# A post-norm attention and gated feed-forward layer on one core: two groups of four sequences replaced by four chunks that run through all stages, with a written order for each engine

### What does this kernel compute?

```
q, k, v = u @ Wq.T + bq, u @ Wk.T + bk, u @ Wv.T + bv         # per feature, along time l = 256
k  = causal_conv(k, ssm_k_kernel) + ssm_k_D * k                # by FFT of length 2*l, per feature
kv = k[16 heads, 8] x v[16 heads, 8]                           # outer product per head and position
y  = causal_conv(kv, ssm_kernel) + kv * D                      # per head
y  = (q * y).sum(axis=1)                                       # 8 x 8 -> 8 per head
x  = layernorm(u + y @ Wo.T + bo)
h  = silu(x @ w1.T * s1) * (x @ w2.T * s2)                     # 128 -> 512
h  = gelu(h @ h1.T * t1); h = gelu(h @ h2.T * t2)              # 512 -> 512, twice
x  = layernorm(x + h @ w3.T * s3)                              # 512 -> 128
```

### What does the change do?

The unit of the attention becomes the chunk of the feed-forward network: 4 tiles of one time block. Chunks 0 and 1 are now the first time block of sequences 0 to 3 and 4 to 7, chunks 2 and 3 the second. Every stage runs by chunk. `head` takes two heads at once (a pair), 512 columns as before: for chunks 0 and 1 one matmul of 256 columns per head, for chunks 2 and 3 two, the second with the products of the first time block, which are kept (`kv0`). The keys' convolution is done with 256-point transforms of 128 positions: `fwd` and `inv` are two plain fp32 matmuls of 512 columns for a chunk. The block before reaches chunks 2 and 3 by a second set of products (`mulx`) that POOL adds (`addx`). All 16 `qkv` tiles are plain fp32. The splits of x, k, `ys` and of the transform matrices go away. `toep` moves from DVE to POOL, the addition of `bo` to x (`xbo`) from POOL to DVE. The weights and `toep` are loaded in four pieces each. Each engine has its own list (`PE_ORDER`, `DVE_ORDER`, `ACT_ORDER`, `POOL_ORDER`), and the PSUM bank of a step is written behind `@`.

```diff
+HALF = 2
+CT = BATCH // HALF
+CHUNKS = LB * HALF
+TILES = CHUNKS * CT
+CW = CT * P
+PAIRS = H // 2
+PW = 2 * NH
+HEADW = CT * NH * NH
...
+PE_ORDER = """
+    qkv 0 @0; qkv 1 @1; spec @2; qkv 2 @3; qkv 3 @4; qkv 4 @5; qkv 5 @6; fwd 0 0 @7; qkv 6 @0; fwd 0 1 @1; qkv 7
...
-        tok = sb("tok", [P, TILES, 3, P])
-        k2 = sb("k2", [P, G, TPG, P])
+        tok = sb("tok", [P, CHUNKS, 3, CW])
+        k2 = sb("k2", [P, 2, CW])
...
+        kv0b = sb("kv0b", [P, PAIRS, 2 * HEADW])
+        kv1 = sb("kv1", [P, KVR, 2 * HEADW])
...
+                full(sp, ("fwd", c, 0))
+                full(sp, ("fwd", c, 1))
+                sp.dma_start(tiles(c), a["x"][c]).then_inc(loaded[f"x{c}"], 16)
...
+                if s[0] == "add":
+                    _, c, r = s
+                    pool.wait_ge(mul_ready, max(nth["mul", c, 2 * r], nth["mul", c, 2 * r + 1]))
+                    t = prod[c % 2]
+                    g.tensor_tensor(t[:, 2 * r, :], t[:, 2 * r, :], t[:, 2 * r + 1, :],
+                                    ALU.add if r else ALU.subtract).then_inc(add_ready, 1)
...
+                elif s[0] == "addx":
+
+                    _, c, r, term = s
+                    t = xs[c % 2][:, 2 * r, :]
+                    if term == 0:
+                        pool.wait_ge(mulx_ready, max(nth["mulx", c - HALF, 2 * r], nth["mulx", c - HALF, 2 * r + 1]))
+                        other = xs[c % 2][:, 2 * r + 1, :]
+                    else:
+                        pool.wait_ge(addx_ready, nth["addx", c, r, term - 1])
+                        pool.wait_ge(mul_ready, nth["mul", c, 2 * r + term - 1])
+                        other = prod[c % 2][:, 2 * r + term - 1, :]
+                    g.tensor_tensor(t, t, other, ALU.add if r or term == 1 else ALU.subtract)\
+                        .then_inc(addx_ready, 1)
...
+                    _, c, p = s
+                    pool.wait_ge(qkv_ready, qkv_of(c))
+                    pool.wait_ge(k2_ready, nth["k2", c])
+                    n = (c - HALF) * PAIRS + p
...
+                        full(pool, ("head", HALF + (n - KVR) // PAIRS, (n - KVR) % PAIRS))
+                    ks = pair(k2[:, c % 2], p).unsqueeze(2).broadcast_to([P, 2 * CT, NH, NH])
+                    vs = pair(tok[:, c, 1], p).unsqueeze(3).broadcast_to([P, 2 * CT, NH, NH])
+                    g.tensor_tensor(kv_of(c, p).rearrange("p (n j i) -> p n j i", j=NH, i=NH), vs, ks, ALU.mult)\
+                        .then_inc(kv_ready, 1)
...
+                elif s[0] == "k2":
+                    c = s[1]
+                    src = full(act, ("inv", c, 1))
+                    if c >= 2:
+                        act.wait_ge(kv_ready, upto("kv", c - 2))
+                    nc.scalar.activation(k2[:, c % 2], src, ACT.Copy).then_inc(k2_ready, 1)
...
+
+                    _, c, i = s
+                    src = full(dve, ("fwd", c, (0, 1, 1, 0)[i]))
...
+                        dve.wait_ge(coef_ready, 4)
+                    if s[0] == "mul" and c >= HALF:
+                        full(dve, ("inv", c - HALF, 1))
+                    far = int(s[0] == "mulx")
+                    out = (xs if far else prod)[c % 2][:, i, :]
+                    by = coef[:, (0, 1, 2, 1)[i], far, :]
+                    by = by.rearrange("p (q e) -> p q e", q=PAIRS).unsqueeze(2).broadcast_to([P, PAIRS, CT, PW])
+                    v.tensor_tensor(out.rearrange("p (q b e) -> p q b e", q=PAIRS, b=CT),
+                                    src.rearrange("p (q b e) -> p q b e", q=PAIRS, b=CT), by, ALU.mult)\
+                        .then_inc(mulx_ready if far else mul_ready, 1)
+                elif s[0] == "qy":
+                    _, c, p = s
+                    n = c * PAIRS + p
+                    src = full(dve, ("head", c, p))
+                    if n < 2:
+                        dve.wait_ge(toep_ready, nth["toep", n])
+                    else:
+                        dve.wait_ge(y_ready, nth["ys", (n - 2) // PAIRS, (n - 2) % PAIRS])
+                    qs = pair(tok[:, c, 2], p).unsqueeze(2).broadcast_to([P, 2 * CT, NH, NH])
+                    v.tensor_tensor(qy[:, n % 2].rearrange("p (n j i) -> p n j i", j=NH, i=NH),
+                                    src.rearrange("p (n j i) -> p n j i", j=NH, i=NH), qs, ALU.mult)\
+                        .then_inc(qy_ready, 1)
+                elif s[0] == "ys":
+                    _, c, p = s
+                    n = c * PAIRS + p
+                    dve.wait_ge(qy_ready, nth["qy", c, p])
+                    if nth[s] == 1:
+                        dve.wait_ge(toep_ready, 4)
+                    if c >= 2:
+                        full(dve, ("ytr", c - 2))
+                    v.tensor_reduce(y[:, c % 2, :, p * PW:(p + 1) * PW],
+                                    qy[:, n % 2].rearrange("p (b m n) -> p b m n", b=CT, m=PW), AX.X, ALU.add)\
+                        .then_inc(y_ready, 1)
...
-                    _, g, h = s
...
-                    else:
-                        dve.wait_ge(y_ready, n - 1)
...
-                    v.tensor_tensor(qy[:, n % 2], src.rearrange("p (t m n) -> p t m n", t=TPG, m=NH), qs, ALU.mult)\
-                        .then_inc(qy_ready, 1)
-                    head_sum()
-                    unsummed.append((g, h))
...
+                elif s[0] == "xbo":
+                    c = s[1]
+                    dve.wait_ge(loaded[f"x{c}"], 16)
...
+                    v.tensor_tensor(tiles(c), tiles(c), bo[:].unsqueeze(1).broadcast_to([P, CT, P]), ALU.add)\
+                        .then_inc(xbo_ready, 1)
...
+                elif s[0] == "fwd":
+                    _, c, part = s
+                    pe.wait_ge(loaded["spec"], 16)
+                    pe.wait_ge(qkv_ready, qkv_of(c))
+                    out = into(s)
+                    nc.tensor.matmul(out, dft[:, part * P:(part + 1) * P], tok[:, c, 0, :], start=True, stop=True)\
+                        .then_inc(made["fwd"], 1)
+                elif s[0] == "inv":
+                    _, c, r = s
+                    if r == 0:
+                        out = into(s)
+                        pe.wait_ge(loaded["idft"], 16)
+                    out = psum[:, bank[s][0], :]
+                    if c < HALF:
+                        pe.wait_ge(add_ready, nth["add", c, r])
...
+                        pe.wait_ge(addx_ready, nth["addx", c, r, 2])
+                    x = (prod if c < HALF else xs)[c % 2][:, 2 * r, :]
+                    nc.tensor.matmul(out, idft[:, r, :], x, start=(r == 0), stop=(r == 1)).then_inc(made["inv"], 1)
+                elif s[0] == "head":
+                    _, c, p = s
+                    pe.wait_ge(toep_ready, nth["toep", 2 * p // QH])
+                    pe.wait_ge(kv_ready, max(nth["kv", n, p] for n in (c, c % HALF)))
...
+                    for h in range(2):
+                        def head(x):
+                            return x.rearrange("p (b h m) -> p b h m", b=CT, h=2)[:, :, h, :]
+
+                        t = toep[:, 2 * p + h, :]
+                        if c >= HALF:
+                            nc.tensor.matmul(head(out), t[:, P:], head(kv_of(c - HALF, p)), start=True, stop=False)
+                        ins = nc.tensor.matmul(head(out), t[:, 0:P], head(kv_of(c, p)), start=(c < HALF), stop=True)
+                    ins.then_inc(made["head"], 1)
```

More of the change, by code:

```diff
@@ L44 @@
 EPS = 1e-5
[L47 to L72, removed]
@@ new lines, with steps_of @@
+"""
+POOL_ORDER = """
+    toep 0-2; add 0 0-1; addx 2 1 0; toep 3; addx 2 0 0; kv 0 0-4; add 1 1; kv 0 5-6; addx 2 1 1; kv 0 7; addx 2
+    1 2; add 1 0; addx 2 0 1; addx 3 1 0; addx 2 0 2; kv 1 0-2; kv 2 0; kv 1 3-7; addx 3 1 1; kv 2 1-4; rs 0; kv
+    2 5-7; addx 3 0 0; addx 3 1 2; addx 3 0 1-2; kv 3 0-2; lop 0 0 1; lop 0 0 3; rs 1; kv 3 3-6; rs 2; kv 3 7;
+    lop 0 1 1; lop 0 1 3; zrs 0; lop 0 2 1; lop 0 2 3; rs 3; zrs 1; lop 0 3 1; lop 0 3 3; zrs 2; zrs 4; zrs 3
+"""
+def steps_of(order):
+    out, banks = [], {}
+    for step in order.split(";"):
@@ L124, in build @@
-def build(nc, a):
-    steps = step_order()
-    bank = banks_of(steps)
-    blocks = [(0,) + s[1:] if s[0] == "up" else s[1:] for s in steps if s[0] in ("up", "hid")]
-    place = {b: n for n, b in enumerate(blocks)}
-    layers = sorted({b[:2] for b in blocks}, key=lambda lc: place[lc + (0,)])
-    hidden_no = {lc: n for n, lc in enumerate(layers)}
-    RING = 4
+        keys = [(kind, *lead, n) for n in range(int(lo), int(hi or lo) + 1)] if lo else [(kind,)]
+        out += keys
+        for key in keys:
+            banks[key] = at
@@ new lines, in steps_of @@
+    return out, banks
+def build(nc, a):
+    pe_steps, bank = steps_of(PE_ORDER)
+    dve_steps, _ = steps_of(DVE_ORDER)
+    act_steps, _ = steps_of(ACT_ORDER)
+    pool_steps, _ = steps_of(POOL_ORDER)
+    nth = {}
+    for steps in (pe_steps, dve_steps, act_steps, pool_steps):
+        seen = {}
+        for s in steps:
+            seen[s[0]] = nth[s] = seen.get(s[0], 0) + 1
```

(13 more changed lines are left out.)

1011 lines of the change are left out of this document (418 added, 593 removed).

### What does the profiler show before the change?

How to read it: one execution, slowest core, us unless ns; L and a number is a source line. 1 busy time by engine, 2 the same in 40 slices (tenths; PEclk the granted TensorE clock), 3 DMA queues, 4 the chain that set the end, 5 groups by cost and what they waited for, 6 DMA issues and landing times.

```text
span 191.7 us, 2508 instructions
## 1 busy us (share of the span) xinstructions
PE 170.8 (89%) x786; PEld 138.6 (72%) x786; DVE 137.5 (72%) x264; ACT 107.7 (56%) x191; POOL 87.6 (46%) x89
## 2 busy tenths in 40 slices
PE   0999789997699997999999999999999999999820
PEld 0568757784488885968888888888887888888610
DVE  0294999599999999999999573463387245883690
ACT  1459633022129605187357848977799985667510
POOL 1288855999947889587722224000023400500060
PEclk9999999999999999999999999999999999999985
DMA  5999920030000000000000000000000000030004
GB/s 138 320 446 380 388 58 0 0 111 2 0 0 0 3 0 2 0 3 0 0 2 0 3 0 0 0 3 2 0 0 0 0 0 3 0 109 2 0 3 113
DMA packets 7424, 10.03 MB, mean 52 GB/s; under 512 B 1009, under 2 KB 6130, under 8 KB 7026
## 3 DMA queue, kind: packets, MB, share of 16 engines
...
## 4 chain that ended last, share of the span: by engine, by line
PE 52%; DVE 21%; issue 6%; POOL 2%; ACT 2%; DVEq 0%
PE psum L885 42%; DVE y L643 6%; DVE qy L727 6%; DVE ysr L676 2%; PE psum L815 2%; DVE prod L706 2%; PE psum L841 2%; PE psum L842 2%; PE psum L843 2%; DVE stats L655 1%; DVE tok L651 1%; POOL kr L420 1%; PE psum L860 1%; DVE tok L764 1%; PE psum L911 1%
## 5 line engine op out<-in xcount | busy, mean ns | idle before, releaser
L885 PE MATMUL psum<-hidden,wr 128*128 128x512 f32 (+1 forms) x296 | 67.4, 386 | 0.0
L885 PEld LDWEIGHTS psum<-hidden,wr 128*128 128x128 f32 x296 | 54.2, 188 | 11.0 <-ACT ring L598 0.3
L629 DVE TENSOR_TENSOR hidden<-ring,hidden 128x512 fp32r<-128x512 f32 x40 | 27.6, 697 | 29.3 <-ACT hidden L487 29.1
L598 ACT ACTIVATE ring<-psum,scales 128x512 f32<-128x512 f32 x48 | 32.7, 686 | 19.8 <-PE psum L885 19.7
L442 POOL TENSOR_TENSOR kv<-tok,k 128x512 f32<-128x512 f32 x32 | 36.5, 1154 | 8.9 <-PE psum L843 8.7
L487 ACT ACTIVATE hidden<-ring 128x512 fp32r<-128x512 f32 x48 | 29.9, 625 | 3.1 <-DVE ring L747 3.0
L448 POOL TENSOR_TENSOR hidden<-ring,hidden 128x512 fp32r<-128x512 f32 x8 | 10.3, 1292 | 38.7 <-ACT hidden L487 38.7
L727 DVE TENSOR_TENSOR qy<-psum,tok 128x512 f32<-128x512 f32 x32 | 21.8, 684 | 1.6
L643 DVE TENSOR_REDUCE y<-qy 128x64 f32<-128x512 f32 x32 | 21.4, 675 | 0.1
L841 PE MATMUL psum<-kv,toep 128*128 128x256 f32 x64 | 19.3, 383 | 0.9 <-DVE qy L727 0.9
L842 PE MATMUL psum<-kv,toep 128*128 128x256 f32 x64 | 19.0, 379 | 0.0
...
## 6 DMA issues: line engine op xcount, KB each, us to landing
...
tok<-in_x SPq DMA_DIRECT2D x4, 256.0 KB, 4.4
out_x<-tok SPq DMA_DIRECT2D x3, 256.0 KB, 2.6
...
xT<-in_xT SPq DMA_DIRECT2D x2, 256.0 KB, 7.9
...
```

Source lines behind the costliest of these rows:

```text
L598: ins = nc.scalar.activation(ring[:, n % RING, :], src, func, scale=sc)
L629: v.tensor_tensor(hidden[:, h, 1, ob, :], ring[:, n % RING, :], hidden[:, h, 0, ob, :].bitcast(F32), ALU.subtract).then_inc(lo_ready, 1)
L885: ins = nc.tensor.matmul(out, wt, xt, start=(i == 0), stop=(i == len(todo) - 1))
```

### What were the times without the change?

| | |
|---|---|
| time, median of 3 runs | 193.91 us (193.58 to 194.11) |
| span of the profiled execution | 191.7 us |
| time of a run outside the span (median less span) | 2.2 us |
| busy: PE, DVE, ACT, POOL | 170.8, 137.5, 107.7, 87.6 us |
| first feed-forward matmul (`up`) starts | 86.88 us after the span's start |

### Did it help?

Run time went down by 4.9%.

The changed kernel takes 183.95 us (median of four runs, 183.69 to 185.61) against 193.94 us before in the same series: a ratio of 0.951 (95% interval 0.947 to 0.954). The profiled execution took 183.98 us with a span of 182.1. The forecast was 183.4 us.

What follows compares the result with a forecast made beforehand. DVE was taken to bound the stage before the first `up`, TensorE the one behind it: 66.6 + 103.8 work + 2.0 stalls + 8.8 tail = 181.2 us span, 183.4 with 2.2 around it; forecast range 180 to 186.

Steps and rivals of the forecast that it cites:

- The start: Before DVE's first multiplication: DVE begins at 8.5 us when `kd` arrives, then `spec`, tiles and `fwd`; multiplication at 13.9 us.
- DVE's list: DVE's operations from its first multiplication to the end of `x1l` of chunk 0: 51.7 us in all.
- The first `up`: Start of the feed-forward blocks: waits for `x1l` of chunk 0, ending at 65.6, plus 1.0; 66.6 us.
- POOL: POOL's work up to chunk 3's inverse transform: through at 67.1 us, wanted at 68.4, so it fits by 1.3.
- TensorE behind the first `up`: From first `up` to last `down`: 103.8 us of TensorE work plus 2.0 us of stalls.
- TensorE's work: Whole kernel: TensorE has about 7.5 us less to do, counting only where TensorE sets the time.
- The tail: From the end of the last `down` to the end of the span: stays at 8.8 us.
- The sum: Whole span: 66.6 + 103.8 + 2.0 + 8.8 = 181.2 us; with 2.2 around it, 183.4.
- DVE's longer stage: Rival before the first `up`: slower pairs, `wbits` and `xbo`; first `up` at 72.7, time 189.5 us; chance 0.21.
- POOL's sums at 1.71 us: Rival, the wait moves to POOL: `inv 3` at 77 instead of 68.4, time 192 to 194 us; chance 0.04.
- slower heads: Rival: head matmuls on runs of 64 columns slow down; at 0.65 us each the time is 199; chance 0.08.
- The stalls at the boundaries: Rival between feed-forward layers: TensorE stalls 6 us in place of 2, time 187.5 us; chance 0.17.

Runs made afterwards that it cites:

- e3: Changed kernel with ten `qy` put back directly behind the `y` whose buffer they need; ratio 0.960 to the kernel before, span 183.7 us.
- e1: Changed kernel plus fourteen unread fp32 matmuls in TensorE's idle time, ahead of a chunk 2 transform and the weight sum; ratio 0.948 to the kernel before.
- e4: Changed kernel plus three unread additions on POOL ahead of the last two sums of chunk 3; ratio 0.966 to the kernel before, span 184.8 us.
- e8: Changed kernel with all heads of chunks 2 and 3 and `inv 3` ahead of the first `up`; ratio 1.027 to the kernel before.
- e6: Changed kernel with silu for gelu in both inner layers, eight table loads fewer, another function; ratio 0.937 to the kernel before.
- e10: Changed kernel with silu for gelu in both inner layers and six early unread TensorE products; ratio 0.957 to the kernel before.
- e11: Changed kernel plus early unread TensorE products, bias tiles ahead of weight tests, fourteen more unread products at two waits; median 181.89 us, ratio 0.940.

### Why was the prediction right, step by step?

- **The start.** DVE's first step came at 6.96 us, on `spec` and not on `kd` (said 8.5, bounds 8.0 to 9.8: missed), and it did not set the start: TensorE's first two tiles held `spec` until 7.60. `spec` took 2.6 us instead of 1.5, since its products ran at half the rate of the earlier trace rows. The errors cancel by luck: first multiplication at 13.71, said 13.9. The price of a tile was luck too: the weight loads at 6.12 and 6.76 in the earlier trace rows follow each other directly, and a tile has two, so a tile took some 1.28 us there, also at half rate. At the full rate it is the 0.64 that was said (four tiles in 2.58 us behind `spec`).
- **DVE's list.** Said 51.7 us; from 14 to 67 us DVE is busy for 51.51, and from its first multiplication to the end of `x1l` for 51.6. `qy` and `y` take 1.19 us a pair (48.99 to 51.37 is two), said 1.20; e3 confirms the 0.2 us each. `wbits` came to 5.9 (said 5.2), `xbo` to 2.1 (2.0).
- **The first `up`.** Here a step failed: "It waits for `x1l` of chunk 0". `x1l` ended at 66.79 (said 65.6) and TensorE came at 67.80 (said 66.6): it was TensorE that set the moment, by 1.0 us. The prediction counted "5 us of room" for TensorE as if its work could lie anywhere in the stage. It couldn't: the room was used up by 4.9 us of waits, most of them for DVE and all ahead of 32 us, and 2.9 us more went to the lower clock behind them. That held DVE too, whose waits for TensorE took the 1.5 us between its 51.6 us of work and 66.79, where 1.0 was said for loads and banks. e1, without those waits of DVE, shows the part of the clock; e3 shows that DVE stood only 1 us behind. By this the first `up` came 1.2 us late.
- **POOL.** Said through at 67.1 against 68.4, 1.3 us of slack; measured 68.98 against 69.86, 0.9. In e4 3.3 us more on POOL became 2.4 on TensorE.
- **TensorE behind the first `up`.** Said 103.8 + 2.0 = 105.8; the last `down` ends at 173.38, so 105.6. The waits in it are 0.8 us, so the work is 1 us above the sum: the work was taken 1 us too low and the stalls 1.2 too high, and to that extent the sum is right by luck. The fillers carry the boundaries (e8), the table loads cost 1.2 us at most (e6, e10).
- **TensorE's work.** Said 7.5 us less; its busy time fell by 6.8, in which the 2.9 of the lower clock lie. Head matmuls took 0.43 us and the fp32 transform 0.87, as priced.
- **The tail.** Said 8.8, measured 182.1 - 173.4 = 8.7.
- **The sum.** 67.8 + 105.6 + 8.7 is 182.1 us, 0.9 above the 181.2 that were said; 1.9 us lie outside the span, where 2.2 were said.
- **The rivals.** DVE's longer stage, POOL's sums at 1.71 us and slower heads did not come. The stalls at the boundaries did not either; e8 shows what they would have been without heads between the blocks.

What is open: why TensorE ran at the lower rate in the first products of some executions and not of others, with and without early work. Together with the landing of `spec`'s data, for which TensorE waited 0.86 us in e1 and 1.38 in e11, it moves the first multiplication between 12.2 and 14.5 us, and none of these kernels controlled it. Nor does a run put the old transforms and splits back: what they cost is read from busy times, not shown by an experiment.
